# A vision-tower layer: ACT's fourth absolute values ahead of image 7, POOL's filter sums of the third pair ahead of the second pair's products

**Profiler page.** One profiled execution on the slowest core, in us unless ns is written; L12 is line 12 of the kernel. 1 busy time (PEld: TensorE's weight loads), 2 busy tenths in 40 slices (PEclk: granted clock), 3 DMA queues, 4 the chain that ended last, 5 costly groups with the idle time before them and its releaser, 6 DMA issues.

```text
span 458.7 us, 9107 instructions
## 1 busy us (share of the span) xinstructions
PE 435.8 (95%) x3445; PEld 393.4 (86%) x3445; DVE 369.8 (81%) x524; ACT 310.1 (68%) x577; POOL 189.9 (41%) x124
## 2 busy tenths in 40 slices
PE   8898979989999799999999999999999999999995
PEld 4775637447899799999999999999999999999995
DVE  4863974773689699799989979998997999885997
ACT  7763142554944668687977868797786879786475
POOL 3021899760000315583554556365485634231000
PEclk9999999989999899999999999999999999999999
DMA  8616601111000777577768858876785877203805
GB/s 285 223 51 193 250 4 46 46 46 47 1 1 2 293 275 251 193 269 275 271 219 249 302 181 266 286 268 220 239 299 189 271 280 249 104 35 106 274 2 183
DMA packets 28225, 83.08 MB, mean 181 GB/s; under 512 B 3525, under 2 KB 18446, under 8 KB 21398
## 3 DMA queue, kind: packets, MB, share of 16 engines
q1 hardware_dynamic: 24006, 71.49, 45.4%
q0 software_dynamic: 3744, 10.23, 6.0%
q10 hardware_dynamic: 432, 0.79, 0.5%
HBM read 72.78 MB, written 9.31 MB: 179 GB/s over the span
## 4 chain that ended last, share of the span: by engine, by line
PE 61%; DVE 8%; issue 2%; DMA 2%; ACT 1%; POOL 0%; DVEq 0%; POOLq 0%
PE psum L1197 29%; PE psum L1182 24%; PE psum L1175 4%; PE psum L1177 2%; PE psum L1211 2%; DMA xs<-rows_d,sources 2%; DVE odd L1429 1%; DVE h_lo L1309 1%; DVE scratch L1292 0%; DVE w L1269 0%; ACT h_hi L1085 0%; DVE odd L1426 0%; DVE odd L1423 0%; DVE x_split L1284 0%; POOL xs L1021 0%
## 5 line engine op out<-in xcount | busy, mean ns | idle before, releaser
L1021 POOL DMA_INDIRECT xs<-rows_d,sources x39 | 66.9, 1715 | 82.6 <-PE psum L1211 42.3
L1028 POOL DMA_INDIRECT ys_d<-y,places x39 | 65.9, 1691 | 83.7 <-DVE y L1325 77.0
L1197 PE MATMUL psum<-w,h_hi 128*128 128x256 f32 x464 | 83.7, 284 | 3.1 <-DVE h_lo L1309 3.1
L1182 PE MATMUL psum<-x_split,w 128*128 128x256 f32 x576 | 71.4, 283 | 3.6 <-issue 2.3
L1197 PEld LDWEIGHTS psum<-w,h_hi 128*128 128x128 f32 x464 | 71.4, 191 | 3.5 <-issue 3.5
L1309 DVE TENSOR_TENSOR h_lo<-scratch,h_hi 128x1024 fp32r<-128x1024 f32 (+1 forms) x64 | 68.3, 1072 | 7.5 <-ACT h_hi L1085 5.9
L1182 PEld LDWEIGHTS psum<-x_split,w 128*128 128x128 f32 x576 | 69.2, 188 | 5.2 <-issue 3.0
L1197 PE MATMUL psum<-w,h_lo 128*128 128x256 f32 x232 | 65.0, 280 | 0.0
L1197 PE MATMUL psum<-w_hi,h_hi 128*128 128x256 f32 x208 | 59.8, 287 | 0.0
L1197 PE MATMUL psum<-w_hi,h_lo 128*128 128x256 f32 x208 | 58.8, 283 | 0.0
L1197 PE MATMUL psum<-w_lo,h_hi 128*128 128x256 f32 x208 | 58.8, 283 | 0.0
(11 more groups left out here) (219 smaller groups left out, 914.8 us busy)
## 6 DMA issues: line engine op xcount, KB each, us to landing
raw<-in_W_dram SPq DMA_DIRECT2D x28, 1024.0 KB, 5.2
odd<-in_W_dram SPq DMA_DIRECT2D x24, 1024.0 KB, 5.2
image<-in_x_dram SPq DMA_DIRECT2D x6, 768.0 KB, 7.2
rows_d<-hrow SPq DMA_DIRECT2D x4, 512.0 KB, 2.9
raw<-ys_d SPq DMA_DIRECT2D x8, 256.0 KB, 4.7
odd<-ys_d SPq DMA_DIRECT2D x8, 256.0 KB, 6.5
image<-in_x_dram SPq DMA_DIRECT2D x4, 384.0 KB, 6.9
b_rows<-in_b_dram SPq DMA_DIRECT2D x1, 1152.0 KB
```

Source lines behind the costliest of these rows:

```text
L1021: pool.indirect_dma_start(xs[:, u % 2, j, :], None, rows_d, bass.IndirectOffsetOnAxis(ap=sources[:, tile:tile + 1].bitcast(U32), axis=0)). ...
L1028: pool.indirect_dma_start(ys_d, bass.IndirectOffsetOnAxis(ap=places[:, tile:tile + 1].bitcast(U32), axis=0), y[:, u % 2, j, :], None).then ...
L1182: mm = pe.matmul(to, w[wpar][:, c, i], x_split[:, par, part, c, :], start=(n == 0 and c == 0), stop=(n == 2 and c == 1))
L1197: mm = pe.matmul(RB[:, 0:M] if last and j else G2[par][:, j * M:(j + 1) * M], h[:, par, ic, j * P:(j + 1) * P], w[wpar][:, ic, :], start=( ...
```

**Starting point.**

| what | before |
|---|---|
| median of 3 runs | 461.12 us (460.84 to 462.58) |
| the profiled execution's own time | 460.53 us |
| its span | 458.7 us |
| TensorE busy | 435.8 us (95%) |
| VectorE busy | 369.8 us (81%) |
| ACT busy | 310.1 us (68%) |
| POOL busy | 189.9 us (41%) |
| mean granted TensorE clock | 0.991 |

**Computes.**

```python
h = tok(x, scharr)                       # gray = 3 colours weighted; two Scharr filters;
                                         # (|edges_0| + |edges_1|) / 2       -> [8, 256, 256]
h = layernorm(h + attn(h, ...))          # irfft(rfft(h) * rfft(K)) + h * D, along the 256 rows
h = layernorm(h + ffn(h, ...))           # router, one shared expert, top 2 of 8 experts
```

**Modification.** ACT takes the absolute values of step 3 (the fourth edges) between the first gray product of image 6 and that of image 7, instead of behind the copies of the kernel's spectrum. POOL sums the filters of step 3 before it begins with the products of pair 0, and the filters of steps 4 and 5 (pair 2) before the products of pair 1.

```diff
# POOL
-            for n in range(3):
+            for n in range(4):
                 sum_filters(n)
-            sum_products(0, (0,))
-            sum_filters(3)
-            sum_products(0, (1, 2))
+            sum_products(0, (0, 1, 2))
             sum_filters(4)
-            sum_products(1, (0, 1))
             sum_filters(5)
-            sum_products(1, (2,))
+            sum_products(1, (0, 1, 2))
             sum_products(2, (0,))
             sum_filters(6)
             sum_products(2, (1, 2))
# ACT
             abs_edges(2)
             gray_first(6)
+            abs_edges(3)
             gray_first(7)
             for k in range(2):
...
-            abs_edges(3)
             gray_hi(6)
             gray_hi(7)
             abs_edges(4)
```

**Predicted.** TensorE was taken to pace the first stage (to 118 us). Removing its second wait (2.4 us) plus 0.3 us gave 2.7, perhaps 2.9 us; 461.1 - 2.8 = 458.3 us, range 456.2 to 460.2.

**Outcome.** Change in run time: -0.85%.

| what | before | after |
|---|---|---|
| median | 461.13 us (460.84 to 462.58, 5 runs) | 457.36 us (456.23 to 457.88, 5 runs) |
| the profiled execution's own time | 460.53 us | 457.11 us |
| its span | 458.7 us | 455.3 us |
| mean granted TensorE clock | 0.991 | 0.995 |

The ratio is 0.9915 (95% interval 0.9891 to 0.9939): 3.8 us faster, 0.8%. Measured once more beside other executions of the kernel before, the changed kernel took 457.34 us against 460.43 us, ratio 0.9927 (0.9906 to 0.9948), so 3.1 us; part of the first difference was a kernel before that ran about 0.7 us longer.

A forecast was written before the change was run, and what follows sets the result against it.

The forecast's parts named there:

- TensorE's wait of 2.39 us: Inside the third pair's spectra, waiting for POOL's filter sum of step 5: claimed to go, for 2.4 us.
- ACT's move: Fourth edges' absolute values before image 7: next edges start at about 43.7 instead of 45.32, but VectorE's products leave 0.3 us.
- the seventh edges start 2.7 to 2.9 us earlier: Edges behind the third pair's spectra: claimed 2.4 + 0.3 = 2.7 us earlier, perhaps 2.9.
- POOL's last filter sum: At 83.10 us, only 1.3 us earlier: TensorE waits some 1.4 us inside the last spectra, still done in time.
- the last products "2.5 to 2.9 us earlier": Second convolution, moments, ACT's normalisation and VectorE's products from 84.99 us: all 2.5 to 2.9 us earlier, shifting everything to the experts.
- the half-speed stretch at 98 to 104 us: Before the experts, clock 0.72, about 1.7 us lost: claimed it may stay, vanish or grow.

**Why the prediction was right, and where its sum was not.**

The prediction was 458.3 us, by 2.8 us of order alone; the kernel took 457.36 us, inside the range of 456.2 to 460.2. The main cause is the one named: POOL's sum of the filters of step 5, which TensorE needs for the second half of the third pair's spectra, came 6 us earlier, so TensorE's wait of 2.39 us for it is gone. With POOL's new order alone the kernel took 457.11 us, with ACT's alone 460.53, and before 460.14 in the same measurement.

- **That ACT's move brings little (0.3 us) was right.** TensorE's wait of 1.54 us ahead of the fifth edges went, and waits of 0.84 and 0.31 us for VectorE's products took most of its place. Without ACT's move TensorE's way from the fourth edges to the last convolution of the first stage is 0.38 us longer (56.95 against 56.57 us).
- **That the seventh edges start 2.7 to 2.9 us earlier was right.** They start 3.24 us earlier, or 3.0 us without the 0.23 us by which the whole trace starts earlier.
- **That POOL's last filter sum comes only 1.3 us earlier and holds TensorE without costing time was right.** It came 1.6 us earlier (1.37 without the trace's start), TensorE waited 1.27 us (1.4 forecast). With that sum moved forward the wait went, and the way to the last convolution still grew by 0.54 us, as much as VectorE's last products started later.
- **The term that failed: the last products "2.5 to 2.9 us earlier", and all behind them.** They came 2.05 us earlier once the trace's start is taken off, and so did the last convolution. The chain before them, through the second convolution, its moments and ACT's square root, came 3.0 us earlier, as far as VectorE's shift: this operation of the layer norm on 4 columns took 1.10 us instead of 0.16. It reads two tensors, and POOL's last filter sum, which used to run before the shift, now ran beside it from 81.50 to 82.76 us; the shift ended at 82.78. With the shift as four operations on one tensor each, the way to the last convolution fell by another 0.65 us.
- **The clock was left at no change, and gave part of the gain.** The prediction treated the half-speed stretch at 98 to 104 us as something that may stay or vanish, and counted the wait of 2.39 us by its length alone. The kernel before with this wait filled by matmuls whose product nobody reads, without any change of order, took 458.92 us against 460.43 of the kernel before beside it, 1.5 us less, though TensorE's way to the last convolution stayed the same (58.66 against 58.62 us). None of its 12 executions had a mean granted clock of 0.988 or less, against 7 of 17 beside it; the changed kernel has none in 11. Where the clock fell in those slow executions is not shown, since no trace of one was kept.

How the gain divides is known only roughly. Measured beside the same 17 executions the changed kernel took 457.34 us, 3.1 us less than the kernel before and 1.6 us less than the kernel with the filled wait. The traces give the order of the work 2.05 us up to the last convolution, but both traces of the changed kernel lose 0.4 to 0.6 us in the experts, for a cause that is open. Between executions of like clock (0.995 or 0.996) the changed kernel is 1.4 us below the filled one. So by these figures some 1.4 to 2.1 us belong to the order and 1.0 to 1.7 us to the clock. The first measurement's 3.8 us had a kernel before that was 0.7 us slower than in the second.

The sum had the order too high and the clock at nothing, errors of opposite sign. That they partly cancelled, so that 458.3 was only 0.9 us off, is luck.

The page "SBUF — State Buffer" of the Trainium skill says under "Who interferes with whom" that a VectorE instruction with two SBUF inputs contends with a GpSimd instruction that reads SBUF, and under "SBUF: two separate sides" that of the two whichever starts first gets the shared ports for its whole instruction. The traces here agree: two-tensor shifts of 1.10 and 1.65 us ended within 0.02 us of POOL's running operation, and one-tensor operations of 0.58 us in all beside the same POOL operation did not wait.

What stays open: the stretch at half clock in the last convolution (5.40 instead of 3.70 us). The profiled executions of the kernel before, of the kernel with POOL's new order alone and of the changed kernel with the shift by columns have it, the others do not, although TensorE's work ahead of it looks alike. That it is missing in the profile of the changed kernel is therefore not shown to be the change's doing.

**What to carry to other kernels.**

An order of calls on a helper engine is worth what the pacing engine waits for; follow the gain hop by hop to the next engine, and at each hop ask which operation of another engine now runs beside it. Where VectorE has a short two-tensor operation on the path and GpSimd works at that time, try it with one tensor and a scalar per partition, or keep GpSimd off; here that took 0.65 us off the way to the last convolution, which the median does not confirm. A wait of TensorE can cost more than its length through the clock (filling one of 2.39 us took 1.5 us off here), so compare the granted clock of many executions before a difference of 1 us is put down to order.

**What the runs showed of the hardware that was not expected.**

- Waits of TensorE of 2.09 to 2.70 us went with a lower mean clock in a part of the executions only: at most 0.988 in 12 of 45 (kernel before), 4 of 10 (ACT's new order alone) and 5 of 10 executions (changed kernel with the last filter sum earlier), the three kernels that have such a wait in their first 100 us, and in none of the 40 of the four that have shorter ones there (at most 1.7 us).
- In one execution, with ACT's new order alone, the granted clock was 0.67 over the 5 us in which a wait of 2.70 us ended (full speed is 2.4 GHz, the lower level 1.2 GHz), and four matmuls took 3.18 instead of 1.98 us.
- VectorE's reciprocal of 4 columns, with one tensor, took 0.18 us beside POOL's work, while the shift right behind it on two tensors of the same size took 0.40 to 1.65 us there.
